# W loaded as 32 rows and then 96, in place of one load of 128 rows

## What was changed

The load of W becomes two loads on the same queue, first partitions 0 to 31 (256 KB), then partitions 32 to 127 (768 KB). Each adds 16 to the semaphore, and TensorE waits for 32 in place of 16.

```diff
-            sp.dma_start(w_in, w_v).then_inc(w_landed, 16)
+
+            sp.dma_start(w_in[0:S, :, :], w_v[0:S, :, :]).then_inc(w_landed, 16)
+            sp.dma_start(w_in[S:P, :, :], w_v[S:P, :, :]).then_inc(w_landed, 16)
             sp.dma_start(x_in[:, 0, :], x_v[0, :, :]).then_inc(x_landed[0], 16)
...
             pe.wait_ge(ident_ready, 1)
-            pe.wait_ge(w_landed, 16)
+            pe.wait_ge(w_landed, 32)
             transpose_w(0)
```

## The program it belongs to

```python
# x (32, 32, 512) f32; mask (32, 512, 512) int32; W (512, 512); b (512,); coeff (32,)
# weights (16, 32, 32); condition (32,)
def first(x, W, b, coeff, mask):
    output = jnp.einsum('bsi,oi->bso', x, W) + b
    sign = (2 * mask - 1).astype(x.dtype)
    diff = jnp.einsum('bsi,bio->bso', x, sign)
    return output + diff * coeff[:, None, None]

def second(x, weights, condition):
    return jnp.einsum('bct,bcd->bdt', x, weights[condition])

x = x + first(x, W, b, coeff, mask)
x = x + second(x, weights, condition)
```

## Baseline

| | |
|---|---|
| time, median of 3 runs (lowest, highest) | 100.32 us (100.08, 100.53) |
| profiled execution: its time, its span | 100.22 us, 98.4 us |
| busy: TensorE, VectorE, ScalarE, GpSimd | 85.7, 55.3, 27.2, 4.0 us |
| moved by DMA; mean rate over the span | 38.96 MB; 396 GB/s |
| mean granted TensorE clock | 0.965 of full speed |

### Its profile

How to read it: one execution, slowest core, us unless ns; L and a number is a source line. 1 busy time by engine, 2 the same in 40 slices (tenths; PEclk the granted TensorE clock), 3 DMA queues, 4 the chain that set the end, 5 groups by cost and what they waited for, 6 DMA issues and landing times.

```text
span 98.4 us, 1603 instructions
## 1 busy us (share of the span) xinstructions
PE 85.7 (87%) x678; PEld 33.1 (34%) x678; DVE 55.3 (56%) x61; ACT 27.2 (28%) x44; POOL 4.0 (4%) x8
## 2 busy tenths in 40 slices
PE   0069996999999999999999999999977987799960
PEld 0068993221228225532233223323211221123410
DVE  2022228915605991299996755575558555853860
ACT  1402222220026234022242242234222222227720
POOL 3000000000660000000000000000000000000000
PEclk9999999985579999999999999999999999999999
DMA  2999999999999999999999999999999999999974
GB/s 40 390 377 400 416 426 426 420 420 423 426 413 420 423 426 420 416 423 416 423 420 420 420 416 420 423 426 426 410 416 420 426 423 420 400 416 383 399 286 126
DMA packets 6876, 38.96 MB, mean 396 GB/s; under 512 B 805, under 2 KB 1125, under 8 KB 2646
## 3 DMA queue, kind: packets, MB, share of 16 engines
q1 hardware_dynamic: 6784, 38.77, 96.5%
q10 hardware_dynamic: 86, 0.10, 0.3%
HBM read 36.77 MB, written 2.10 MB: 395 GB/s over the span
## 4 chain that ended last, share of the span: by engine, by line
PE 44%; DMA 40%; DVE 11%; issue 2%; DVEq 1%
DMA raw<-in_mask_Bx4096x_ik_dram 35%; PE acc L386 11%; PE acc L381 10%; DVE sgn L277 9%; DMA x<-in_L_cond_W_dram 5%; PE gat L428 4%; PE acc L345 3%; PE mix L401 3%; PE acc L342 2%; PE mix L360 2%; PE gat L451 2%; PE acc L360 2%; PE acc L343 2%; DVE y L295 2%; PE mix L418 1%
## 5 line engine op out<-in xcount | busy, mean ns | idle before, releaser
L277 DVE TENSOR_SCALAR sgn<-raw,twice_c,minus_c 128x2048 f32<-128x2048 int32 x30 | 39.4, 1342 | 14.2 <-DMA raw<-in_mask_Bx4096x_ik_dram 10.7
L386 PE MATMUL acc<-sgn,xT 128*32 128x512 f32 (+1 forms) x256 | 34.3, 603 | 2.8 <-DVE sgn L277 2.7
L381 PE MATMUL acc<-wT,xT 128*32 128x512 f32 (+1 forms) x256 | 34.4, 614 | 0.9 <-DVE xT L265 0.9
L205 ACT ACTIVATE x<-acc 128x512 f32<-128x512 f32 x31 | 18.5, 598 | 49.8 <-PE acc L386 49.8
L386 PEld LDWEIGHTS acc<-sgn,xT 128*32 128x32 f32 x256 | 7.8, 112 | 25.2 <-issue 12.6
L381 PEld LDWEIGHTS acc<-wT,xT 128*32 128x32 f32 x256 | 8.2, 113 | 20.7 <-issue 20.6
L401 PE MATMUL mix<-x,w2r 128*32 128x512 f32 x62 | 8.4, 594 | 0.0
L342 PE MATMUL acc<-ident,x 128*128 128x128 f32 x8 | 2.8, 447 | 5.8 <-DMA x<-in_L_cond_W_dram 5.8
L295 DVE SCALAR_TENSOR_TENSOR y<-bias_all,w2r,mix 128x512 f32<-128x512 f32 (+1 forms) x8 | 5.9, 742 | 1.9 <-PE mix L401 1.9
L252 DVE COPY wT<-acc 128x512 f32<-128x512 f32 x2 | 1.4, 692 | 5.5 <-PE acc L345 2.8
L342 PEld LDWEIGHTS acc<-ident,x 128*128 128x128 f32 x8 | 2.2, 328 | 5.8 <-issue 5.8
(11 more groups left out here) (46 smaller groups left out, 34.5 us busy)
## 6 DMA issues: line engine op xcount, KB each, us to landing
raw<-in_mask_Bx4096x_ik_dram SPq DMA_DIRECT2D x30, 1024.0 KB, 17.4
sgn<-in_x_dram SPq DMA_DIRECT2D x2, 1024.0 KB, 11.4
out_dram<-y SPq DMA_DIRECT2D x7, 256.0 KB, 9.0
raw<-in_mask_Bx4096x_ik_dram SPq DMA_DIRECT2D x3, 512.0 KB, 17.4
x<-in_L_cond_W_dram SPq DMA_DIRECT2D x1, 1024.0 KB, 4.9
raw<-in_mask_Bx4096x_ik_dram SPq DMA_DIRECT2D x1, 256.0 KB, 17.6
raw<-in_mask_Bx4096x_ik_dram SPq DMA_DIRECT2D x2, 128.0 KB, 17.4
out_dram<-y SPq DMA_DIRECT2D x1, 192.0 KB, 2.1
```

The lines of the kernel that those rows point to most:

```text
L205: nc.scalar.activation(x1[:, b % SLOTS, :], acc[j][:, :], ACT.Copy).then_inc(x1_ready, 1)
L277: nc.vector.tensor_scalar(sgn[:, b % SLOTS, :], raw[:, b % SLOTS, :], twice_c[:, b:b + 1], minus_c[:, b:b + 1], ALU.mult, ALU.add).then_in ...
L381: nc.tensor.matmul(bank[S * t:S * t + S, 0:w], x_of(g, j, t), wT[:, D * t + lo:D * t + lo + w], start=True, stop=False)
L386: return nc.tensor.matmul(bank[S * t:S * t + S, 0:w], x_of(g, j, t), sgn[:, slot, D * t + lo:D * t + lo + w], start=False, stop=True)
```

## On the chip

New time over old: 1.0122, so slower.

The changed kernel takes 101.42 us (101.19 to 101.58), against 100.08 us for the kernel before in the same runs. The ratio is 1.0122, with a 95% interval of 1.0103 to 1.0141: slower by some 1.2 us (the medians differ by 1.34). The profiled execution took 101.19 us, its span is 99.4 us.

The account below looks back on a forecast made before the run. The prediction took the load queue to bound the kernel and summed 100.32 us, less 0.2 for earlier flow, plus 0.05 for the second load, to about 100.15 us, with a range of 99.4 to 100.9.

Parts of the forecast that it names:

- the load queue bounds the kernel: Load queue, whole kernel: its packets fill 96.5% of the span on all sixteen DMA engines, near 420 GB/s until the tail.
- only the time at which data flow and the bytes behind it reach the end: Load queue: a shift of a few tenths in TensorE's start stays hidden behind some seven masks of backlog; bytes stay the same.
- a smaller first load lets data flow sooner: Start of the load queue: a first load with a quarter of the rows readies sooner; 0.2 us gained, at most about 0.7.
- the second load costs an issue and sixteen completion packets: Load queue at W: one more issue and sixteen completion packets, under 0.1 us, entered in the sum as 0.05.
- the last stores: End of the kernel: 192 KB land in 2.1 us, 32 KB in 1.8, so preparation by row looks small, against a large gain.
- The way to slower that was named: First load of W: 32 rows spread unevenly over sixteen engines, later loads wait, up to 102.8 us; slower by over 0.5%: 0.14.

## Looking back

### Why the prediction was wrong

The main cause of the slower time: a load that writes only part of the 128 partitions keeps all DMA engines busy at a lower rate, 255 and 289 GB/s between 3 and 7 us where the kernel before ran at 434 and 353, and a kernel whose load queue never rests does not get that back. By 9 us the changed kernel had moved 487 KB less, 1.16 us at the steady 420 GB/s; the time is 1.2 us longer.

That the partitions covered are the cause, and not something beside them, is shown by what was changed one at a time. Two loads of the same bytes of W, each over all 128 partitions, took 100.25 us, the kernel before beside them 100.02. Rows read from another tensor, 16 KB apart, took 101.58 us with the cut at partition 32 and 100.25 us without it. W in two loads of 64 partitions each took 102.20 us. Three masks of 1 MB cut at partition 32 in mid-stream added 11.2 us.

Point by point:

- That the load queue bounds the kernel, and that only the time at which data flow and the bytes behind it reach the end: right. TensorE started 1.23 us later and had caught up by 40 us, in part because its clock stood at half speed for a shorter time. The load of one mask was then issued 0.64 us earlier than before and yet landed 1.11 us later; a later mask kept its 18.46 us in the queue and was simply 1.12 us later.
- That a smaller first load lets data flow sooner, 0.2 us of gain: the traces fit it, without showing it firmly. By 3 us the changed kernel had moved 141 KB more, 0.3 us, but that is one profiled execution of each, and three kernels with W's place filled by one load had moved 254, 238 and 311 KB by then, against 395 KB.
- That the second load costs an issue and sixteen completion packets, under 0.1 us: this is the step that failed. It priced the load by its packets alone and took for granted that 8 KB packets pass at one rate whatever partitions they go to. The runs showed about 0.50 us for 8 KB on an engine in place of 0.31 (an estimate from busy share and rate between 3 and 5 us). From 141 KB ahead at 3 us to 487 KB behind at 9 us is 628 KB, 1.5 us. The packets that were counted were the small part: a second load over all partitions cost 0.3%, by its interval at most 0.6%.
- The evidence used for it, the last stores of 96 and 32 rows that land in 2.1 and 1.8 us: it speaks of how soon a small transfer on a nearly idle queue is done (the last slice of the page before is at 126 GB/s). It cannot show what a transfer over part of the partitions does to a full queue.
- The way to slower that was named, some engines with up to 64 KB more than others and 102.8 us: the right kind of danger by the wrong mechanism. With the cut the engines' mean busy share was 0.98 at 255 GB/s, so no engines stood idle for others, and an equal cut at 64, which needs no engine to carry more than another, lost even more.
- The range ended at 100.9 us, below all six runs (101.19 to 101.58): what the partitions of a load cost was in no term of the sum.

The Trainium skill, SBUF - State Buffer, section "Door 1: The DMA port swizzle", says that the rate depends on how many of the 16 SBUF ports the partitions of a load reach, that partitions 0 to 63 reach only eight, as 0 to 31 do, and gives about 218 GB/s for them. The traces agree where they can: W in two loads of 64 partitions ran at 233 and 215 GB/s between 3 and 7 us. No row of a trace names a port, so that the loss arises at these ports is the page's account; shown here is that it follows the partitions of a load and not its source or number. An estimate of the size, on the assumption, which no run tests, that each half of the partitions has its own limit, 224 GB/s, the mean of those 233 and 215: the 256 KB for partitions 0 to 31 take 1.2 us in place of 0.6, and of the 768 KB the 512 KB for partitions 64 to 127 alone take 2.3 us in place of 1.9 for all, 1.0 us more. The measured 1.2 us is near it.

What stays open: why one cut costs 1.2 us at the start and 2.7, 3.9 and 4.5 us for the three masks in mid-stream (read from the dips of the rate). The 0.3 us of earlier flow explains only a small part. A load over 32, 64 or 96 partitions also brings that many rows in place of 128, and no run separates the two; that the engines stayed busy (0.96 to 1.04 between 3 and 9 us) speaks against a lack of rows, but does not rule out that the way in which few rows are dealt out to the engines has a part.

### What to carry to other kernels

Where the load queue bounds a kernel, let each large load cover all 128 partitions; if it must come in parts, cut along the free dimension, which cost 0.3% here (by its interval at most 0.6%), and not along partitions, which cost 1.2% (32 and 96) and 2.2% (64 and 64) for one load of 1 MB. In a trace, a busy share near 1 with GB/s well below the steady rate, for packets of the same size, says that the engines are being slowed, not starved: look at where such a load writes before counting packets. And a price taken from a small transfer on an idle queue is no price for the same shape in a full one.

### What the runs showed that was not expected

A cut load slows its neighbours. With three masks of 1 MB cut at partition 32 in mid-stream, 167, 246 and 254 packets of 8 KB took over 0.4 us in and around the three dips of the rate that followed, though a cut mask has only 128 and its neighbours covered all partitions. The mean cost was 3.7 us for each cut, more than the whole mask needs at full rate (2.5 us). By the 218 GB/s that the Trainium skill, SBUF - State Buffer, section "Door 1: The DMA port swizzle", gives for partitions 0 to 63, an estimate for 1 MB is 4.8 us in place of 2.5, 2.3 us more. The measured cost is higher in each dip: 2.7, 3.9 and 4.5 us.

The distance of the rows in memory did not matter: rows of 8 KB that stand 16 KB apart, in place of one behind the other, left the time at a ratio of 1.0014.
